# Layer 3 attention: stores of the next quad's rows issued ahead of this quad's bias loads, rows made four quads ahead

## The chip, the cores and the metric

The kernel runs on one core of one Trainium2 chip. The metric is the device time of one execution in microseconds (us). Before the change the median of 3 runs is 3405.09 us (3401.25 to 3412.91).

## The reference

The program is a stack of four layers, each with an attention-like mixer and a gated feed-forward part. The change touches only the mixer of layer 3: causal attention with relative position rows that are skewed, 16 heads of 8 values. The hidden state there is 4 sequences of 1024 tokens (the shapes in the function are overridden by its inputs).

```python
def srel_skew(x):
    b, h, n, _ = x.shape
    v = jnp.pad(x, ((0, 0), (0, 0), (0, 0), (1, 0)))
    return v.reshape(b, h, n + 1, n)[:, :, :n, :]
...
srel = srel_skew(jnp.einsum('bhnd,hmd->bhnm', qx, ex))
inv_dim = 1.0 / np.sqrt(d / NH)
qk = (jnp.einsum('bhnd,bhmd->bhnm', qx, kx) + srel) * inv_dim
mask = 1000000000.0 * jnp.triu(jnp.ones((n, n), dtype=x.dtype), 1)
atten = jax.nn.softmax(qk - mask, axis=-1)
out = jnp.einsum('bhnm,bhmd->bhnd', atten, vx).transpose(0, 2, 1, 3).reshape(b, n, d)
return out @ Wp.T + bp
```

What matters is `srel`: each query row gets a bias that is a row of products with the relative embedding, shifted by one more place for each query.

## The kernel before, in words

Each engine has its own instruction stream, written by its own generator, and the streams meet through semaphores. In the attention of layer 3 the work is cut into 512 units (`UNITS`). A unit is one head and one block of 128 queries. Four heads (`JG`) with the same block of queries are a quad, so there are 128 quads; the block index i runs from 0 to 7 (`NI`), and unit i works on (i + 1) * 128 keys, so the quads of a group of eight grow from small to large. Two groups are a pair.

The bias of a quad goes a long way round. TensorE makes its rows in banks 6 and 7 (`rel_pe`, L2543), ScalarE copies them to one of two row tiles (`rel_act`, L2552), and SyncE stores them with two DMAs to a scratch in device memory whose row pitch makes the skew (`rel_out_sp`, L2562 and L2563; 512 KB and 256 KB). SyncE then loads the skewed rows to one of three bias tiles with one DMA, or two for i of 3 and more (`rel_back_sp`, L2575 and L2574). For i of 2 and more GpSimd derives a further stretch of the bias from it, for i of 4 and more two (`rel_pool`, L2584 and L2586). VectorE then adds the bias to the scores in PSUM and takes the least value of each row (`weights_dve`, L2617), ScalarE takes the exponential (L2628), TensorE transposes the weights (L2640), ScalarE and VectorE copy them out of PSUM (L2655 and L2669), and TensorE multiplies them with the values (L2684).

All DMAs of the stage are issued by SyncE, in the order in which `attention_sp` writes them. For each quad it is: store the rows of this quad, in some quads six loads of the stacked queries and keys of the next pair (`stack_sp`, L2497; quads 4 to 7 of the first group of a pair, in seven pairs), then load the bias of this quad. A wait in that stream holds all that is written behind it. `rel_out_sp` waits for ScalarE's copy of the rows and for the load that last read the same scratch. `rel_back_sp` waits for the release of the bias tile by VectorE and GpSimd (three quads earlier, `R`) and for its own store to have landed. Each slot of the scratch and each bias tile is used again after three quads. `AHEAD` = 3 says how many quads ahead of the scores the rows are made: in `attention_pe` and `attention_act` the rows of quad q + 3 are made at the third unit of quad q, and the first three before the first unit. In the first group of all pairs but the last, the values of the next pair are made at quad 4 (`values_made_pe`, L2514).

## Time and profile before

| | us |
|---|---|
| median of 3 runs | 3405.09 |
| the profiled execution | 3411.51 |
| its span | 3409.5 |
| VectorE busy | 2557.3 (75%) |
| TensorE matmul busy | 2455.0 (72%) |
| ScalarE busy | 1631.6 (48%) |
| GpSimd busy | 520.9 (15%) |

The span is the time between the first and the last instruction of the profiled execution. Busy shares are means over stages with different limits; the stage of the change lies between about 2342 and 3311 us, which is 28% of the span. The granted clock of TensorE is 1.00 for 2.4 GHz and 0.50 for 1.2 GHz; a stretch between has parts at either level.

### The profile page before, as it was taken

What the parts mean: (1) busy time and instruction counts of PE and PEld (TensorE: products, weight loads), DVE (VectorE), ACT (ScalarE), POOL (GpSimd) and SP (SyncE); (2) the same over time, 40 slices, a digit from 0 to 9 for tenths busy, and PEclk for the clock granted to TensorE, in tenths of its full rate; (3) what the DMA queues carried; (4) which work ended last, traced back from release to release, by engine and by line L of the source; (5) the groups of instructions that cost most, each with busy time, mean ns of one, the idle gap of its engine ahead of it and who ended that gap; (6) DMA issues with size and microseconds to landing.
All of it is one profiled execution on the core that took longest, in us unless ns stands there. A gap on an engine that the chain in (4) does not pass through costs nothing.

```text
span 3409.5 us, 39747 instructions
## 1 busy us (share of the span) xinstructions
PE 2455.0 (72%) x13729; PEld 1328.0 (39%) x13729; DVE 2557.3 (75%) x5554; ACT 1631.6 (48%) x3182; POOL 520.9 (15%) x530
## 2 busy tenths in 40 slices
PE   3697967868678686796823079964777777877778
PEld 1333333333334333343302023323555555555554
DVE  3496999989999999898894757862656666666663
ACT  1345345353453533534323146653666666666652
POOL 0000303003021030210302000031222121221210
PEclk9698978979779787796765579976999999999999
DMA  2001101101101010110100041026777677777741
GB/s 69 2 24 36 38 30 27 32 22 33 35 26 34 22 31 26 30 34 19 37 11 26 23 118 38 1 87 169 214 207 214 202 216 207 201 210 219 205 146 50
DMA packets 312995, 286.88 MB, mean 84 GB/s; under 512 B 16504, under 2 KB 286474, under 8 KB 311226
## 3 DMA queue, kind: packets, MB, share of 16 engines
q1 hardware_dynamic: 312794, 284.34, 29.1%
q8 instruction: 108, 1.77, 0.2%
q14 instruction: 93, 0.76, 0.1%
HBM read 151.45 MB, written 124.45 MB: 81 GB/s over the span
## 4 chain that ended last, share of the span: by engine, by line
DVE 40%; PE 28%; ACT 14%; issue 13%; POOL 2%; DMA 2%; SPq 1%; DVEq 0%; POOLq 0%; ACTq 0%
DVE t L2617 4%; PE banks L2640 3%; PE banks L2684 3%; ACT t L2552 2%; DVE t L1017 2%; PE banks L2601 2%; DVE t L1169 2%; DVE t L952 2%; ACT L144 1%; POOL t L2584 1%; ACT t L1395 1%; DVE t L807 1%; DVE t L808 1%; DVE t L1704 1%; DVE t L1700 1%
## 5 line engine op out<-in xcount | busy, mean ns | idle before, releaser
L2640 PE MATMUL banks<-ident,t 128*128 128x128 f32 x2304 | 391.0, 290 | 132.5 <-ACT xT L2655 47.8
L2617 DVE CUSTOM_DVE_ANT_0 t<-banks,t 128x896 f32<-128x896 f32 (+7 forms) x512 | 381.4, 752 | 138.2 <-PE banks L2603 76.3
L2628 ACT ACTIVATE t<-t 128x896 f32<-128x896 f32 (+7 forms) x512 | 398.5, 779 | 175.6 <-DVE t L2617 175.1
L2640 PEld LDWEIGHTS banks<-ident,t 128*128 128x128 f32 x2304 | 259.9, 144 | 239.0 <-ACT xT L2655 63.8
L2584 POOL TENSOR_TENSOR t<-t 128x512 f32<-128x512 f32 x96 | 122.3, 1274 | 779.0 <-DMA t<-relative_scratch 697.3
L2601 PE MATMUL banks<-t 128*128 128x512 bf16 (+3 forms) x768 | 216.2, 337 | 10.2 <-DVE t L2617 10.1
L548 POOL TENSOR_TENSOR t<-t 128x512 f32<-128x512 f32 x28 | 48.1, 1718 | 914.0 <-ACT t L520 914.0
L1085 PE MATMUL banks<-t 128*128 128x512 f32 x256 | 143.3, 643 | 42.4 <-DVE t L1165 32.6
L1740 ACT ACTIVATE t<-t 128x16 f32<-128x16 f32 x256 | 82.5, 322 | 183.9 <-DVE t L1704 142.3
L1119 ACT ACTIVATE t<-banks 128x512 f32<-128x512 f32 x128 | 76.5, 597 | 191.3 <-PE banks L1085 191.1
L2669 DVE COPY xT<-banks 128x512 f32<-128x512 f32 (+1 forms) x192 | 123.7, 644 | 42.6 <-PE banks L2640 42.6
L1089 PE MATMUL banks<-t 128*128 128x512 f32 x256 | 141.3, 635 | 13.0 <-DVE t L1169 12.4
L144 ACT ACT_TABLE_LOAD x94 | 120.6, 1283 | 62.6 <-DMA t<-in_fu 17.6
L2669 DVE COPY t<-banks 128x512 f32<-128x512 f32 (+1 forms) x192 | 115.0, 599 | 45.5 <-PE banks L2640 45.5
L1099 PE MATMUL banks<-t 128*128 128x512 f32 x256 | 142.4, 639 | 1.4 <-DVE t L1169 1.4
L2753 DVE RECIPROCAL t<-banks 128x4 f32<-128x4 f32 x128 | 23.3, 182 | 158.1 <-PE banks L2688 156.8
L2552 ACT COPY t<-banks 128x1024 f32<-128x1024 f32 x128 | 127.3, 994 | 27.2 <-PE banks L2543 23.9
L422 PE MATMUL banks<-t 128*128 128x512 f32 x256 | 119.1, 610 | 2.5 <-DVE t L582 2.5
L2603 PE MATMUL banks<-t 128*128 128x128 bf16 x512 | 114.8, 224 | 0.0
L2684 PE MATMUL banks<-xT,t 128*32 128x128 f32 x2560 | 92.4, 295 | 22.6 <-ACT xT L2655 22.6
L2543 PE MATMUL banks<-t 128*128 128x256 bf16 x512 | 80.3, 281 | 30.4 <-DMA t<-cut_scratch 22.4
L1596 POOL COPY t<-t 128x256 f32<-128x256 f32 x8 | 4.1, 518 | 620.0 <-ACT t L1576 620.0
(452 smaller groups left out, 6076.4 us busy)
## 6 DMA issues: line engine op xcount, KB each, us to landing
relative_scratch<-t SPq DMA_DIRECT2D x128, 512.0 KB, 5.2
t<-relative_scratch SPq DMA_DIRECT2D x128, 512.0 KB, 4.4
relative_scratch<-t SPq DMA_DIRECT2D x128, 256.0 KB, 5.5
t<-in_wmoe SPq DMA_DIRECT2D x64, 384.0 KB, 3.0
t<-relative_scratch SPq DMA_DIRECT2D x80, 256.0 KB, 3.0
t<-cut_scratch SPq DMA_DIRECT2D x192, 64.0 KB
t<-t SPq DMA_DIRECT2D x16, 512.0 KB, 4.2
cut_scratch<-t SPq DMA_DIRECT2D x8, 768.0 KB, 3.5
```

What stands on the lines that cost most here:

```text
L144: self.nc.scalar.preload_act_table_set(name)
L1085: mm(bank(ps, E0), w[:, 0, j], x, start=True, stop=True).then_inc(*e.mark("gate", u, n))
L1089: mm(bank(ps, E0 + 1), w[:, 1, j], m.xs[:, x1 % 2], start=True, stop=True).then_inc(*e.mark("up", u, n))
L1099: mm(bank(ps, E0 + 2), w[:, 2, j], m.hid[:, (n - 1) % 2], start=(n == 1), stop=(n == 2 * E1)).then_inc(*e.mark("down", u, n - 1))
L2552: nc.scalar.copy(s.rows[quad % NR][:], k.ps[:, 6:8].rearrange("p b (j z) -> p (b j) z", j=2)).then_inc(*a.mark("rows", quad))
L2584: nc.gpsimd.tensor_tensor(s.bias[r][:, :, 5 * P:6 * P], s.bias[r][:, :, 7 * P:], rep(s.other[:], 1, JG), ALU.mult).then_inc(*g.mark())
L2601: nc.tensor.matmul(ps[:, b0 + lo // TB, 0:hi - lo], s.q[z][:, j8, 1 + i * P:1 + (i + 1) * P], s.k[z][:, j8 // 2, lo:hi], start=True, stop= ...
L2617: nc.vector.tensor_tensor_reduce(s.s[z][:, 0:n], ps[:, b0:b0 + 1 + i // 4, :].rearrange("p b n -> p (b n)")[:, 0:n], s.bias[r][:, j, WIDE ...
L2628: nc.scalar.activation(s.s[z][:, 0:n], s.s[z][:, 0:n], ACT.Exp, scale=-1.0, bias=s.least[:, z:z + 1]).then_inc(*a.mark("weights", u))
L2640: nc.tensor.transpose(ps[:, 4 + c % 2, (t - lo) * P:(t - lo + 1) * P], s.s[u % NS][:, t * P:(t + 1) * P], k.ident[:]).then_inc(*e.mark("tu ...
L2669: nc.vector.tensor_copy(s.pt[quad % 2][j][:, lo:hi].rearrange("p t n -> p (t n)"), bank(ps, 4 + CHUNK_BANKS[u, lo] % 2, (hi - lo) * P)).th ...
L2684: nc.tensor.matmul(ps[j * PAD:(j + 1) * PAD, 7, 0:P], s.v[n // 2 % 2][:, t, (n % 2) * JG + j], s.pt[quad % 2][j][:, t, :], start=(t == 0), ...
```

## The change

The rows are made four quads ahead (`AHEAD` = 4), the scratch has four slots (`RS` = 4), and SyncE issues the stores of quad q + 1 before the loads of quad q. There are still three bias tiles (`R`) and two row tiles (`NR`). The edit adds three lines to the file, so lines after it have numbers higher by three.

```diff
-R, NS, NR, AHEAD = 3, 3, 2, 3
+R, RS, NS, NR, AHEAD = 3, 4, 3, 2, 4
...
     if quad >= NR:
-        act.wait_ge(k.queue(f"rel_out{(quad - NR) % R}"), quad - NR)
+        act.wait_ge(k.queue(f"rel_out{(quad - NR) % RS}"), quad - NR)
...
 def rel_out_sp(k, s, quad):
-    sp, r, (e, a, v, g) = k.nc.sync, quad % R, att3_lines(k)
+    sp, r, (e, a, v, g) = k.nc.sync, quad % RS, att3_lines(k)
     out = k.queue(f"rel_out{r}")
     k.sp.wait_ge(a, "rows", quad)
-    if quad >= R:
-        k.sp.wait_ge(k.queue(f"rel_back{r}"), quad - R)
+    if quad >= RS:
+        k.sp.wait_ge(k.queue(f"rel_back{(quad - RS) % R}"), quad - RS)
...
-    k.sp.wait_ge(k.queue(f"rel_out{r}"), quad)
+    k.sp.wait_ge(k.queue(f"rel_out{quad % RS}"), quad)
     if i >= 3:
-        sp.dma_start(s.bias[r][:, :, 4 * P:5 * P], shifted(s, r, P)).then_inc(*back.mark())
-    sp.dma_start(s.bias[r][:, :, 6 * P:], shifted(s, r, REL)).then_inc(*back.mark(quad))
+        sp.dma_start(s.bias[r][:, :, 4 * P:5 * P], shifted(s, quad % RS, P)).then_inc(*back.mark())
+    sp.dma_start(s.bias[r][:, :, 6 * P:], shifted(s, quad % RS, REL)).then_inc(*back.mark(quad))
...
 def attention_sp(k, s, keep):
+
     stacking = None
+    rel_out_sp(k, s, 0)
     for quad in range(QUADS):
         m, step = divmod(quad, 2 * NI)
         if step == 4 and m + 1 < PAIRS:
             stacking = stack_sp(k, s, keep, m + 1)
-        rel_out_sp(k, s, quad)
+        if quad + 1 < QUADS:
+            rel_out_sp(k, s, quad + 1)
         if stacking:
             for _ in range(3):
                 next(stacking, None)
```

SyncE's stream from the load of quad 2 on, before the change. `rel_out2` and the like are the semaphores of the stores by slot, `rel_back` those of the loads by bias tile, `att3_act`, `att3_dve` and `att3_pool` those of the engines:

```order
175 L2575 DMA t<-relative_scratch 128x4x256 [waits rel_out2]
176 L2562 DMA relative_scratch<-t 128x4x256 [waits rel_back0,att3_act]
177 L2563 DMA relative_scratch<-t 128x4x128
178 L2574 DMA t<-relative_scratch 128x4x128 [waits rel_out0,att3_dve]
179 L2575 DMA t<-relative_scratch 128x4x256
180 L2562 DMA relative_scratch<-t 128x4x256 [waits rel_back1,att3_act]
181 L2563 DMA relative_scratch<-t 128x4x128
182 L2497 DMA t<-cut_scratch 8x4x1024 [waits made3_pool]
183 L2497 DMA t<-cut_scratch 8x4x1024 x5
184 L2574 DMA t<-relative_scratch 128x4x128 [waits rel_out1,att3_dve]
185 L2575 DMA t<-relative_scratch 128x4x256
```

Each load waits for the stores right ahead of it: row 178 for rows 176 and 177, row 184 for rows 180 and 181. The change takes them apart. The same place, from the load of quad 2 to the load of quad 4, after the change:

```order
177 L2575 DMA t<-relative_scratch 128x4x256 [waits rel_out2]
178 L2562 DMA relative_scratch<-t 128x4x256 [waits rel_back0,att3_act]
179 L2563 DMA relative_scratch<-t 128x4x128
180 L2574 DMA t<-relative_scratch 128x4x128 [waits rel_out3,att3_dve]
181 L2575 DMA t<-relative_scratch 128x4x256
182 L2562 DMA relative_scratch<-t 128x4x256 [waits rel_back1,att3_act]
183 L2563 DMA relative_scratch<-t 128x4x128
184 L2497 DMA t<-cut_scratch 8x4x1024 [waits made3_pool]
185 L2497 DMA t<-cut_scratch 8x4x1024 x5
186 L2574 DMA t<-relative_scratch 128x4x128 [waits rel_out0,att3_dve]
187 L2575 DMA t<-relative_scratch 128x4x256
```

The rows alternate as before, but rows 178 and 179 are now the stores of quad 4, not of quad 3, and row 180 waits for a store (`rel_out3`) that stands one load earlier, ahead of row 177. Before, row 178 waited for the store directly in front of it.

ScalarE's stream at the start of the stage, before the change (L2552 is the copy of a quad's rows, L2628 the exponential):

```order
1506 L2552 COPY t<-banks 128x1024 x3
1507 L2628 ACTIVATE t<-t 128x128 x2
1508 L2552 COPY t<-banks 128x1024
1509 L2628 ACTIVATE t<-t 128x128 x2
1510 L2655 COPY t<-banks 128x128
```

Three copies stand first, and the fourth comes after two exponentials. After the change it is four:

```order
1506 L2552 COPY t<-banks 128x1024 x4
1507 L2628 ACTIVATE t<-t 128x128 x2
1508 L2552 COPY t<-banks 128x1024
1509 L2628 ACTIVATE t<-t 128x128 x2
1510 L2655 COPY t<-banks 128x128
```

One more copy stands ahead of the first exponential, and each later one is of a quad one further ahead. In TensorE's stream the products L2543 move in the same way: 16 instead of 12 stand ahead of the first scores.

## Rows read from the trace of the kernel before

**Rows 1.** Windows, two stretches: start:end, length, busy us (instructions), granted clock, DMA share, GB/s

```profile
0.00:2341.70 2341.70, 1612.25 (x4615) 735.66 (x4615) 1898.54 (x3840) 961.30 (x1985) 319.81 (x370) 0.80 0.12 35
2341.70:3310.60 968.90, 761.87 (x8827) 553.07 (x8830) 622.35 (x1657) 642.38 (x1150) 201.12 (x160) 0.96 0.73 206
```

**Rows 2.** Waits of the stage, 2340 to 3310: total us, times, longest us

```profile
POOL t L2584 <- DMA t<-relative_scratch: 697.3, 88, 34.9
...
DVE t L2617 <- DMA t<-relative_scratch: 41.1, 2, 36.7
```

**Rows 3.** Waits of VectorE from 2412.2 to the stage's end

```profile
DVE t L2617 <- POOL t L2586: 10.5, 10, 2.1
```

**Rows 4.** Timeline of SyncE at the start: start us, us, what

```profile
2337.51 0.36 SPq L2575 DMA_DIRECT2D t<-relative_scratch  x1
...
2338.46 0.51 SPq L2563 DMA_DIRECT2D relative_scratch<-t  x1
2343.61 0.36 SPq L2575 DMA_DIRECT2D t<-relative_scratch  x1
...
2358.76 3.68 SPq L2497 DMA_DIRECT2D t<-cut_scratch  x6
```

**Rows 5.** Waits of SyncE's queue, 2340 to 3310

```profile
SPq L74 <- DMA relative_scratch<-t: 517.7, 124, 6.8
```

**Rows 6.** Line L2575, issue of the bias load to its landing

```profile
DMA to landing us min/median/max: 3.5/4.4/8.1
```

**Rows 7.** Timeline of VectorE, first units of quads 0 and 4

```profile
2341.68 0.29 DVE L2617 CUSTOM_DVE_ANT_0 t<-banks,t 128x128 f32<-128x128 f32 x1 [36.68 <-DMA t<-relative_scratch]
...
2374.22 0.82 DVE L2617 CUSTOM_DVE_ANT_0 t<-banks,t 128x640 f32<-128x640 f32 x1 [3.00 <-POOL t L2586]
```

**Rows 8.** Windows by group of eight quads, from its first L2617

```profile
2341.70:2412.20 70.50, 49.86 (x481) 35.45 (x482) 37.59 (x101) 39.41 (x70) 12.54 (x10) 0.82 0.84 217
2412.20:2470.00 57.80, 45.57 (x554) 32.92 (x553) 39.04 (x106) 40.20 (x73) 12.58 (x10) 1.00 0.70 205
2470.00:2533.80 63.80, 49.99 (x570) 36.53 (x569) 39.11 (x106) 40.79 (x74) 12.57 (x10) 0.95 0.79 209
2533.80:2594.90 61.10, 48.14 (x554) 34.82 (x553) 39.09 (x106) 40.30 (x73) 12.55 (x10) 0.94 0.67 197
2594.90:2654.60 59.70, 47.43 (x571) 34.85 (x570) 39.06 (x106) 40.70 (x74) 12.59 (x10) 1.00 0.81 224
...
2899.70:2958.50 58.80, 46.94 (x554) 33.94 (x553) 38.95 (x105) 40.20 (x73) 12.58 (x10) 0.97 0.70 202
...
3197.20:3254.50 57.30, 45.43 (x554) 33.01 (x553) 39.00 (x106) 40.24 (x73) 12.59 (x10) 1.00 0.71 207
3254.50:3310.60 56.10, 44.69 (x524) 32.20 (x525) 38.09 (x102) 36.37 (x67) 12.58 (x10) 0.94 0.51 151
...
2412.20:3254.50 842.30, 667.32 (x7826) 485.42 (x7825) 546.66 (x1458) 566.61 (x1015) 176.01 (x140) 0.97 0.73 209
```

**Rows 9.** Timelines of four engines: the bias of quad 12

```profile
2420.10 0.99 ACT L2552 COPY t<-banks 128x1024 f32<-128x1024 f32 x1
...
2421.12 0.36 SPq L2562 DMA_DIRECT2D relative_scratch<-t  x1
...
2425.76 0.74 SPq L2575 DMA_DIRECT2D t<-relative_scratch  x1
...
2432.07 1.27 POOL L2584 TENSOR_TENSOR t<-t 128x512 f32<-128x512 f32 x1 [7.47 <-DMA t<-relative_scratch]
...
2434.72 0.82 DVE L2617 CUSTOM_DVE_ANT_0 t<-banks,t 128x640 f32<-128x640 f32 x1 [0.47 <-POOL t L2586]
```

**Rows 10.** Timeline of TensorE: the same product in quad 11 and quad 27

```profile
2439.78 1.08 PE L2684 MATMUL banks<-xT,t 128*32 128x128 f32 x32
...
2562.80 1.94 PE L2684 MATMUL banks<-xT,t 128*32 128x128 f32 x32
```

**Rows 11.** Window of three us in which stacked loads are under way

```profile
2365.00:2368.00 3.00, 1.57 (x32) 1.04 (x29) 1.55 (x5) 2.38 (x4) 0.00 (x0) 1.00 1.10 137
```

More of the change, by code:

```diff
@@ L2857, in attention3_buffers @@
     nc, s = k.nc, Bag()
-    s.scratch = nc.dram_tensor("relative_scratch", (R, JG, P, QW), F32, kind="Internal").ap()
+    s.scratch = nc.dram_tensor("relative_scratch", (RS, JG, P, QW), F32, kind="Internal").ap()
     s.rel_d = nc.dram_tensor("rel_scratch", (3, P, REL), BF16, kind="Internal").ap()
```

## The prediction

> **What bounds the kernel now.** I read the windows first, to put a size on the stage. The attention of layer 3 takes 968.9 us of the 3409.5 us span, and nothing ahead of it is touched [rows 1]. What can be won lies in those 968.9 us. The waits of the stage come next. The largest is GpSimd's, 697.3 us for the bias loads [rows 2]. It is no price: GpSimd has 201 us of work in 969 us [rows 1], so it stands idle whatever is done. The reader should look at who waits for GpSimd and for the loads, and that is VectorE's L2617. It waits 41.1 us in two places for a load [rows 2], 36.7 of them at the very start, while the stage is being set up; and after the first group 10.5 us in 10 places for GpSimd's L2586 [rows 3]. So of the work after the first group the bias path is seen to stop VectorE for 10.5 us only. The rest is the loop of scores, exponential, transposition and copies between TensorE, ScalarE and VectorE, which the change leaves as it is.
>
> The first group is another matter. Its eight quads take 70.5 us, and other groups 56.1 to 63.8 us [rows 8]. There no lead has been built, and SyncE's stream sets the pace: a load at 2337.51, the next store right behind it, its second DMA at 2338.46, and then nothing until the next load at 2343.61, because that load waits for the store directly in front of it [rows 4]. That is 6.1 us a quad, of which some 4.6 us are the wait. Over the stage this wait adds up to 517.7 us in 124 places [rows 5].
>
> The windows by group give the price of a quiet group. Groups at clock 1.00 with the bias in time take 57.8 and 57.3 us [rows 8]. The first group of a pair also makes the next pair's values and brings its stacked loads; the one at clock 1.00 takes 59.7 us. The others are longer, up to 63.8 us at 0.95 and 61.1 us at 0.94 [rows 8]. Where VectorE waits for GpSimd, it waits at quad 4, the first that needs both GpSimd operations. TensorE then often falls from 2.4 to 1.2 GHz for some us: the same 32 products take 1.94 us instead of 1.08 us [rows 10]. This is how a wait of about 1.5 us turns into a group that is 3.4 us longer (61.1 less 57.7).
>
> **The change, part by part.** *The order of stores and loads.* The load of quad q now waits for a store that was issued one load earlier. In quad 12 the old order ran like this [rows 9]: rows copied 2420.10 to 2421.09, stores from 2421.12, load at 2425.76, GpSimd at 2432.07, ready two operations of 1.27 us later at 2434.6, and VectorE at 2434.72 after a wait of 0.47 us. With the change the copy at 2420.10 is that of quad 13, as rows are made one quad earlier. Its stores take about 1 us to issue, and the loads of quad 12 can follow at 2422.1, as their bias tile was released by the last L2617 of quad 9, at about 2420.9 by VectorE's timeline, their own store having landed long before. That is 3.7 us earlier. The load now finds the stores of quad 13 ahead of it on the same engines. A load takes 3.5 to 8.1 us to land, 4.4 in the middle [rows 6]. I let it take 2.5 us longer: GpSimd starts at 2422.1 + 6.3 + 2.5 = 2430.9 and is done at 2433.4, 1.3 us ahead of need. From both sides: no longer at all (3.8 us ahead), or the full 3.7 us between the middle and the longest landing (0.1 us ahead). The wait of this group goes at either end.
>
> In quads 4 to 7 of the first group of a pair six stacked loads lie between the stores and the bias load, 3.68 us of issue for the cheapest batch [rows 4]. They lie there before and after. Quad 4 gains only what SyncE was behind, its best case being that of the group of 59.7 us. So these groups can come to 59.7 us but not to 57.8.
>
> *The sum.* (a) First group: from 70.5 to 59.7 us, the quiet group with the same work, is 10.8 us. Quad 4 now starts at 2374.22, 32.5 us after the first unit [rows 7], against 22.5 us in the second group (2434.72 less 2412.2, rows 8 and 9), so the place of this gain is the first four quads. The stores of quad 1 now go ahead of the first load, which VectorE is waiting for. Their issue falls into SyncE's idle time, but their transfer may push the landing; I charge 1 us of the at most 3.7 us. Net 9.8 us, bounds 6 and 13. (b) Groups 1 to 14 take 842.3 us [rows 8]. A group with the bias in time is not always at clock 1.00: one takes 58.8 us at 0.97 [rows 8], and VectorE's timeline has no wait for GpSimd in it. I therefore price a quiet group at 0.3 to 0.8 us above the best: seven second groups of pairs at 58.3, six first groups with new values at 60.5, and the last first group, which has none, at 57.6. That is 408.1 + 363.0 + 57.6 = 828.7 us, a gain of 13.6. Lower bound: nothing but part of the waits of 10.5 us goes, say 5; upper bound: all at the best, 7 x 57.6 + 6 x 59.7 + 57.3 = 818.7, a gain of 23.6. (c) The last group, 56.1 us at 0.94 [rows 8] with a wait of 1.2 us by the timeline: 2.6 us, bounds 1 and 3.4. (d) The fourth batch of rows ahead of the first unit costs ScalarE 0.99 us, the length of the copy in rows 9, and TensorE four products. Both stand idle there until the first bias has landed, so nothing, or 1 us if the copy has to wait for the store of quad 1 beyond that. (e) The number of DMAs, copies and products is the same; the fourth scratch slot costs nothing. Sum: 9.8 + 13.6 + 2.6 = 26.0 us.
>
> The profiled execution took 3411.5 us, 6.4 us above the median of the runs. From it the sum gives 3385.5; from the median 3379.1. As some of the 6.4 us may be the very waits that go, I take 3382, 0.7% below the median of 3405.1. A difference of 0.3%, 10.2 us, is about what can be told from no change.
>
> **A rule that speaks against it.** The bias load of quad 12 landed in about 6 us with only its own, finished, store ahead of it [rows 9]. The Trainium skill ("DMA: Bandwidth & Descriptors", Queues, rings and completion order) says that a DMA's semaphore increment is an ordered write: it lands only after every earlier write of that DMA engine, across its queues. By that rule a load's completion would now also wait for the writes of the next quad's stores, which before had all been awaited. No row of this trace shows a load behind an unfinished store. With it the load would take the longer of the two ends above and the gain at quad 4 shrinks to almost nothing; without it the shorter. The second rival says what would follow at worst.
>
> **The rivals.** *Nothing to be told (15%).* Only the first group gets shorter, and not fully, since the 16 DMA engines are nearly full there (share 0.84, rows 8) and stay so with a lead to build; TensorE's clock falls at quad 4 as often as before, because idle time that lies in the loop brings it down too. For it speaks the group of 0.97 without a wait. Against it, the groups with waits of 1.5 us and more are all at 0.95 or below, as the two of 63.8 and 61.1 us [rows 8]. Time: 6 us from the first group and 3 elsewhere, 3396.
>
> *Loads behind stores (5%), slower.* Place: quads 4 to 6 of the seven first groups of pairs. While stacked loads are under way the engines are at a share of 1.10 and move 137 GB/s only [rows 11], against 205 GB/s in a quiet group. If the next quad's 768 KB then pass ahead of the bias load, they take 768 / 205 = 3.7 us more, quad 4 is late by about 3 us, and at 3.4 us of loss for 1.5 us of wait each such group loses 7 us: 7 x 7 = 49 us, less the 10.5 us that these groups lose already and the 16 us won in the others, which is 22 us slower, 3427. It decides from the point where the middle landing of these loads passes about 9 us from issue. Against it: the stores are issued ahead of the six stacked loads, 3.7 us and more before the bias load, so most of their bytes are through.
>
> *All goes quiet (15%).* TensorE keeps 2.4 GHz throughout since no wait breaks its work: (a) 12, (b) 23.6, (c) 3.4, together 39 us, 3366. For it: the two groups that take 57.3 and 57.8 us. Against: the 58.8 at 0.97.
>
> *The change does not take hold (under 3%, within "nothing to be told").* If the rows of quad q + 1 were late, the load of quad q would hang behind them. ScalarE makes them at the third unit of quad q - 3, before the bias tile for quad q is released at that quad's end, so the release stays the last condition.
>
> **How the numbers follow.** The forecast case has 65%, with 3372 to 3392 as its own range; all quiet 15%, nothing to be told 15%, loads behind stores 5%. The range for 8 in 10 goes from 3365, which takes in the quiet case, to 3399, which takes in the other. Faster by over 0.3% (below 3394.9): the forecast, all quiet, and a little of the third, 0.81. Within 0.3%: 0.14. Slower (above 3415.3): 0.05.
>
> **What the profile after will show.** In SyncE's waits the 517.7 us for stores shrink to well under half, and waits for VectorE's release and ScalarE's rows take their place. The first group takes about 60 us, and its quad 4 comes about 22 to 24 us after the first unit. VectorE's wait for L2586 after the first group goes from 10.5 us to under 3. Groups stand at 57.3 to 61 us. The middle landing of L2575 rises from 4.4 to between 5 and 8 us. The first L2617 comes not more than 3.7 us later than now. I am wrong if the first group still takes over 66 us, if the landing passes 9 us, or if the groups with a clock below 1.00 are as many as before while no wait for GpSimd is left.

## The result, and the profile after

The changed kernel takes 3395.59 us (median of 20 runs, 3387.86 to 3410.04), the kernel before 3407.07 us in the same comparison (20 runs, 3392.16 to 3417.19). The ratio is 0.9967, with a 95% interval of 0.9955 to 0.9979. That is 11.5 us or 0.3% faster. The forecast was 3382 us, 23 us below the median then known and 26.0 us by its sum: the direction and the range held, the size was about half of the one and under half of the other.

The span of the profiled execution is 3391.4 us against 3409.5. Of these 18.1 us, 6.6 lie ahead of the first L2617 of the attention (2335.1 us against 2341.7), where the change touches nothing but the setup of the first rows, so they can't be booked to it. (The profiles of this document begin the attention anywhere between 2330.3 and 2342.9 us.) The stage itself, from the first to the last L2617, is what to compare. Windows of the changed kernel, as in [rows 1] and [rows 8], first the groups 1 to 14 together and the whole stage, then single groups (start:end, length, busy us by PE, PEld, DVE, ACT and POOL, granted clock, DMA share, GB/s):

```profile
2396.30:3240.90 844.60, 661.95 (x7756) 486.86 (x7825) 547.34 (x1457) 566.33 (x1015) 175.72 (x140) 0.97 0.77 208
2335.10:3292.50 957.40, 748.44 (x8740) 550.12 (x8824) 622.70 (x1657) 640.86 (x1149) 200.85 (x160) 0.97 0.77 208
...
2335.10:2396.30 61.20, 44.88 (x476) 33.22 (x482) 37.38 (x100) 39.17 (x70) 12.53 (x10) 0.92 0.99 251
2396.30:2455.10 58.80, 46.47 (x549) 34.07 (x553) 39.03 (x105) 40.27 (x73) 12.55 (x10) 0.97 0.67 201
2455.10:2518.70 63.60, 48.37 (x565) 35.96 (x569) 39.27 (x105) 40.77 (x74) 12.54 (x10) 0.97 0.91 212
...
3058.60:3123.60 65.00, 49.47 (x566) 36.56 (x570) 39.40 (x106) 40.80 (x74) 12.54 (x10) 0.95 0.90 207
...
3240.90:3292.50 51.60, 41.61 (x512) 30.05 (x519) 37.98 (x102) 35.36 (x66) 12.59 (x10) 1.00 0.48 147
```

The stage went from 968.9 to 957.4 us, 11.5 us less, which is the difference of the medians too. The reader is to see where it came from: the first group 70.5 to 61.2 us (9.3 less), the last 56.1 to 51.6 us (4.5 less), and the fourteen groups between from 842.3 to 844.6 us. There nothing was won. The DMA share in the third group rose from 0.79 to 0.91.

SyncE's queue no longer stands behind its own stores. Where [rows 5] had 517.7 us, the same view has 15.2, and waits for the rows of ScalarE are the largest now (226.6 us in this one row; it names L2655, the copy that starts as the copy of the rows ends):

```profile
SPq L2562 <- ACT t L2655: 226.6, 51, 7.2
...
SPq L74 <- DMA relative_scratch<-t: 15.2, 9, 2.4
```

But VectorE's wait for GpSimd after the first group, which was 10.5 us [rows 3], did not go. It moved. All 9 of these waits now lie in the first groups of pairs, 8 of them at quads 5 to 7:

```profile
DVE t L2617 <- POOL t L2586: 13.7, 9, 3.7
```

The timeline of SyncE at quads 20 and 21, the first of such a group with stacked loads, shows how close things follow now. The first row is the load of quad 20, the next two are the stores of quad 22, the last two the loads of quad 21:

```profile
2469.03 0.50 SPq L2575 DMA_DIRECT2D t<-relative_scratch  x1
2469.63 0.44 SPq L2562 DMA_DIRECT2D relative_scratch<-t  x1
2470.12 0.53 SPq L2563 DMA_DIRECT2D relative_scratch<-t  x1
2470.69 5.19 SPq L2497 DMA_DIRECT2D t<-cut_scratch  x6
2475.99 0.38 SPq L2574 DMA_DIRECT2D t<-relative_scratch  x1
2476.41 1.49 SPq L2575 DMA_DIRECT2D t<-relative_scratch  x1
```

Here is the GpSimd operation that waits for the load issued at 2476.41:

```profile
2486.89 1.27 POOL L2584 TENSOR_TENSOR t<-t 128x512 f32<-128x512 f32 x1 [7.94 <-DMA t<-relative_scratch]
```

10.5 us pass from the issue of this load to the operation. Issue to landing of the bias loads (L2575, min/median/max), first of the whole changed kernel, then of its quads 20 to 24 (2468 to 2500):

```profile
DMA to landing us min/median/max: 3.6/5.1/11.6
...
DMA to landing us min/median/max: 7.4/10.1/10.4
```

The second store of quad 22, issued at 2470.12, lands 8.7 us later, at 2478.84, so it is still under way when the load of quad 21 is issued. In the kernel before, the loads of quads 20 to 23 landed like this (2486 to 2520):

```profile
DMA to landing us min/median/max: 5.3/5.8/6.8
```

### The profile page after: what moved, and what is told of

Read it like the earlier page. It is cut to its first block, busy times and chain, and to the rows that moved or that the text cites. A ratio compares the mean times of both kernels' runs of the same rounds, so it can differ in the third digit from the quotient of the medians.

```text
span 3391.4 us, 39659 instructions
## 1 busy us (share of the span) xinstructions
PE 2436.2 (72%) x13641; PEld 1325.4 (39%) x13729; DVE 2558.5 (75%) x5554; ACT 1630.7 (48%) x3182; POOL 520.7 (15%) x530
## 4 chain that ended last, share of the span: by engine, by line
DVE 40%; PE 29%; ACT 15%; issue 10%; DMA 2%; SPq 2%; POOL 2%; DVEq 0%; POOLq 0%; ACTq 0%
PE banks L2640 4%; PE banks L2684 4%; DVE t L2617 3%; ACT t L2552 3%; DVE t L1017 2%; DVE t L1169 2%; ACT L144 1%; PE banks L2601 1%; DVE t L952 1%; DVE t L807 1%; DVE t L1700 1%; DVE t L1704 1%; PE banks L1085 1%; DVE t L808 1%; ACT t L1395 1%
## 5 line engine op out<-in xcount | busy, mean ns | idle before, releaser
L2617 DVE CUSTOM_DVE_ANT_0 t<-banks,t 128x896 f32<-128x896 f32 (+7 forms) x512 | 381.7, 753 | 133.3 <-PE banks L2603 73.5
L2628 ACT ACTIVATE t<-t 128x896 f32<-128x896 f32 (+7 forms) x512 | 398.5, 779 | 168.5 <-DVE t L2617 167.9
L2601 PE MATMUL banks<-t 128*128 128x512 bf16 (+3 forms) x688 | 192.9, 327 | 5.6 <-issue 1.7
L1089 PE MATMUL banks<-t 128*128 128x512 f32 x256 | 143.4, 644 | 10.6 <-DVE t L1169 10.1
L2552 ACT COPY t<-banks 128x1024 f32<-128x1024 f32 x128 | 127.2, 994 | 29.4 <-PE banks L2543 24.2
L2684 PE MATMUL banks<-xT,t 128*32 128x128 f32 x2560 | 90.1, 290 | 22.5 <-ACT xT L2655 22.2
L2543 PE MATMUL banks<-t 128*128 128x256 bf16 x512 | 80.0, 280 | 32.6 <-DMA t<-cut_scratch 22.7
```

Of the source, the lines that this page charges most:

```text
L1089: mm(bank(ps, E0 + 1), w[:, 1, j], m.xs[:, x1 % 2], start=True, stop=True).then_inc(*e.mark("up", u, n))
L2552: nc.scalar.copy(s.rows[quad % NR][:], k.ps[:, 6:8].rearrange("p b (j z) -> p (b j) z", j=2)).then_inc(*a.mark("rows", quad))
L2601: nc.tensor.matmul(ps[:, b0 + lo // TB, 0:hi - lo], s.q[z][:, j8, 1 + i * P:1 + (i + 1) * P], s.k[z][:, j8 // 2, lo:hi], start=True, stop= ...
L2617: nc.vector.tensor_tensor_reduce(s.s[z][:, 0:n], ps[:, b0:b0 + 1 + i // 4, :].rearrange("p b n -> p (b n)")[:, 0:n], s.bias[r][:, j, WIDE ...
L2628: nc.scalar.activation(s.s[z][:, 0:n], s.s[z][:, 0:n], ACT.Exp, scale=-1.0, bias=s.least[:, z:z + 1]).then_inc(*a.mark("weights", u))
L2684: nc.tensor.matmul(ps[j * PAD:(j + 1) * PAD, 7, 0:P], s.v[n // 2 % 2][:, t, (n % 2) * JG + j], s.pt[quad % 2][j][:, t, :], start=(t == 0), ...
```

## The experiments

"Stage" is the time from the first to the last L2617, "waits" VectorE's wait for GpSimd after the first group, both from the one profiled execution of each kernel. The profile of e3 is of its fastest execution, 3370.26 us with a median of 3379.48, so its stage is shorter than is usual for it. Ratios are to the kernel before in the same comparison. Each run is told in one of the parts below.

| kernel | stage | groups 1 to 14 | waits | ratio to before (95%) |
|---|---|---|---|---|
| before | 968.9 | 842.3 | 10.5 | 1 |
| changed | 957.4 | 844.6 | 13.7 | 0.9967 (0.9955 to 0.9979) |
| e1 changed, no stacked loads | 944.1 | 832.8 | 0 | 0.9945 (0.9925 to 0.9965) |
| e2 before, no stacked loads | 952.1 | 829.3 | 5.4 | 0.9978 (0.9960 to 0.9995) |
| e3 changed, stacked loads last | 936.0 | 825.4 | 0 | 0.9934 (0.9910 to 0.9958) |
| e4 changed, stacked loads last and spread | 944.3 | 833.0 | 0 | 0.9958 (0.9945 to 0.9972) |
| e5 before, rows four ahead | 1004.7 | 875.6 | 0 | 1.0082 (1.0051 to 1.0112) |
| e6 changed, rows three ahead | 1014.6 | 891.9 | 50.0 | 1.0139 (1.0118 to 1.0160) |
| e7 e3 with ScalarE's copies swapped | 895.1 | 786.3 | 0 | 0.9771 (0.9754 to 0.9789) |
| e8 before, stacked loads last | 1032.4 | 906.3 | 54.0 | 1.0187 (1.0162 to 1.0211) |
| e9 e3, swapped in quad 4 | 919.5 | 808.4 | 0 | 0.9859 (0.9839 to 0.9879) |
| e10 e3, swapped in quads 5 to 7 | 895.1 | 786.8 | 0 | 0.9776 (0.9761 to 0.9791) |
| e11 changed, swapped | 930.5 | 821.2 | 23.8 | 0.9888 (0.9860 to 0.9915) |
| e12 before, swapped | 949.6 | 829.2 | 29.2 | 0.9939 (0.9924 to 0.9954) |

Three theories were on the table. A: in quads 4 to 7 of the first group of a pair the next quad's stores, the stacked loads and the bias load get in each other's way. B: the store ahead of the load does it, stacked loads or not. C: TensorE's clock alone keeps the groups long.

### Without the stacked loads (e1, e2)

```diff
-    z = n // 2 % 2
-    pe.wait_ge(k.queue("stacked"), n // 2)
+    z = 0
+    pe.wait_ge(k.queue("stacked"), 0)
...
-        if step == 4 and m + 1 < PAIRS:
-            stacking = stack_sp(k, s, keep, m + 1)
```

Both kernels leave out the queries and keys of seven of the eight pairs, and use those of the first pair in their place (`z = 0`, also for the scores).

> The changed kernel without the stacked loads inside the attention (L2497, 168 of 192): queries and keys of the first pair stand in for those of the other seven, so this part of the computation is wrong and its time is read as a bound. Theory A (in quads 4 to 7 of the first group of a pair the next quad's stores, six stacked loads and the bias load crowd the DMA engines, and bias loads land 10 us after their issue): all groups with new values come to 59.7 to 60.8 us instead of 60.6 to 65.0, the first group to about 57 to 59 instead of 61.2, VectorE's wait for L2586 after the first group falls from 13.7 us to under 1, the longest landing of L2575 from 11.6 to under 8; the whole is 15 to 20 us shorter than the changed kernel. Theory B (it is the store ahead of the load, stacked or not): the waits stay over 8 us and the groups at 62 us and more. Theory C (TensorE's clock alone): the groups stay at the same clock, 0.95 to 0.97, and at over 62 us.

> The kernel before the change without the stacked loads inside the attention, the same part left out as in the first run. It is the partner of that run: the two differ by the change alone. Theory A: here the change brings what was forecast, so this run is 18 to 28 us longer than the changed kernel without stacked loads. Theory C (quiet groups fall to 1.2 GHz at quad 4 whatever is waited for): the change is worth only its first group, 9 to 12 us. Theory B: under 12 us too, with waits for L2586 left in the changed one.

Measured: e1 3382.52 us, e2 3395.38 us. Two windows of e1, a first and a second group of a pair, and its group 14:

```profile
2454.10:2515.00 60.90, 48.66 (x565) 35.93 (x569) 39.07 (x105) 40.80 (x74) 12.53 (x10) 0.97 0.65 195
2515.00:2573.60 58.60, 46.47 (x549) 33.73 (x553) 38.95 (x105) 40.18 (x73) 12.56 (x10) 0.97 0.67 203
...
3171.00:3228.30 57.30, 45.18 (x550) 33.02 (x554) 39.01 (x106) 40.24 (x73) 12.58 (x10) 1.00 0.69 208
```

With the stacked loads gone no wait for the bias is left and the longest landing is 6.4 us, as A had it and against B. The first groups of pairs take 60.9 us each, where the changed kernel has 60.6 to 65.0. The stage is 13.3 us shorter than the changed kernel's, not 15 to 20, and the ratios (0.9945 and 0.9967, with intervals that overlap) say 7.5 us. But the pair of runs misses A's second number: e1 is only 12.9 us below e2 by the medians and 8.0 us by the stages, not 18 to 28. e2's groups 1 to 14 take 829.3 us with waits of 5.4 us, and e1's take 832.8 us with none. Thirteen of e1's fourteen groups have the clock at 0.97; of e2's, seven stand at 1.00. So C holds as well: taking the waits away does not make a group quiet. And the stacked loads are not all that kept the change small: without them it is worth 12.9 us by the medians, with them 11.5.

### The place of the stacked loads (e3, e4)

```diff
         if quad + 1 < QUADS:
             rel_out_sp(k, s, quad + 1)
+        rel_back_sp(k, s, quad)
         if stacking:
             for _ in range(3):
                 next(stacking, None)
-        rel_back_sp(k, s, quad)
```

e4 has `range(2 - quad % 2)` in the same place.

> The changed kernel with the six stacked loads of a quad issued behind its bias load instead of ahead of it. If what hurts is that the bias load stands behind its own quad's stacked loads, the landing of quads 4 to 7 of the first groups falls from 10 us to 5 to 7, the waits for L2586 to under 3 us, and these groups to about 60.5 us, 12 us less in all. If the DMA engines are simply full over the four quads (Theory A as throughput), quad 4 gets better but quads 5 to 7 still stand behind the stacked loads of the quad before: waits of 5 to 10 us stay and the gain is 3 to 6 us.

> The changed kernel with the stacked loads behind the bias load and spread over eight quads (4 and 2 of them in turn, quads 4 to 11 of the pair) instead of six in each of four. Theory A as throughput: half the stacked bytes a quad, so the loads land within 6 to 7 us, waits for L2586 after the first group fall under 2 us, the groups with new values come to 59.7 to 60.8 us and the whole is 10 to 15 us faster than the changed kernel, about 22 us faster than before. Theory B or C: no change against the changed kernel, within 3 us.

Measured: e3 3379.48 us, e4 3386.87 us, before 3401.23 us in this comparison. Neither has a wait for the bias after the first group. The loads of L2575 in e3, quads 20 to 24 (2460 to 2490):

```profile
DMA to landing us min/median/max: 4.6/7.2/8.4
```

7.2 us where the changed kernel has 10.1. The load is also issued earlier. The same place in SyncE's timeline of e3, from the load of quad 20 over a store of quad 22 to the load of quad 21:

```profile
2460.43 0.93 SPq L2575 DMA_DIRECT2D t<-relative_scratch  x1
2461.41 2.47 SPq L2497 DMA_DIRECT2D t<-cut_scratch  x6
...
2464.41 0.51 SPq L2563 DMA_DIRECT2D relative_scratch<-t  x1
...
2466.14 0.69 SPq L2575 DMA_DIRECT2D t<-relative_scratch  x1
```

The load of quad 21 is issued 16.7 us after the group's first L2617 (2449.4), in the changed kernel 21.3 us after it (2476.41 less 2455.1). Issuing the six stacked loads holds SyncE for 5.19 us there, with the bias load behind them. The same bytes flow in the same four quads; only the six stacked loads stand behind the bias load of their quad, not in front. So, with the next quad's stores ahead of the load in both kernels, it is the place of the six in the queue that let quads 5 to 7 fall behind, by a later issue and a longer landing. That is the first of the two outcomes expected for e3, with 12 us less in all: it is 11 us by the ratios (0.9934 and 0.9967) and 21.4 us by the two stages. The outcome expected if the engines were simply full over the four quads (waits of 5 to 10 us left) did not come. Two windows of e3, first groups of pairs that differ in the clock alone:

```profile
2449.40:2509.80 60.40, 48.35 (x565) 36.02 (x569) 39.05 (x105) 40.79 (x74) 12.56 (x10) 0.97 0.75 223
...
2568.40:2627.80 59.40, 47.21 (x565) 34.89 (x570) 39.03 (x106) 40.74 (x74) 12.56 (x10) 1.00 0.75 227
```

Spreading the loads over eight quads (e4) brings no more. Its stage is 8.3 us longer than e3's with no wait in either; six of e3's groups 1 to 14 stand at clock 1.00 and one of e4's. Against the changed kernel e4 is 13.1 us shorter by the stage but only 3 us by the ratios (0.9958 and 0.9967), where 10 to 15 us were expected; its groups with new values take 60.9 us, just above the 59.7 to 60.8 us that were expected. So what the waits cost over many executions is known only roughly, as 3 to 11 us (e4, e1 and e3 by the ratios); that they go is plain in each profile.

### One half of the change alone (e5, e6), and the stacked loads last without it (e8)

```diff
# e5, against the kernel before
-R, NS, NR, AHEAD = 3, 3, 2, 3
+R, NS, NR, AHEAD = 3, 3, 2, 4
# e6, against the changed kernel
-R, RS, NS, NR, AHEAD = 3, 4, 3, 2, 4
+R, RS, NS, NR, AHEAD = 3, 4, 3, 2, 3
```

e8 is the kernel before with the diff of e3's place of the stacked loads, its own stores left ahead of the load.

> The kernel before with rows made four quads ahead (AHEAD = 4) and nothing else: SyncE's order and the three scratch slots stay. A bias load still waits for the store issued right before it. If the order of SyncE's stream is what shortened the first group, this one stays at 68 to 71 us there, and the whole within 4 us of before; SyncE's waits for stores stay near 500 us. If it was the early rows, the first group falls to 62 us or less and VectorE's wait for L2586 after it from 10.5 to under 5 us.

> The changed kernel with rows made three quads ahead as before (AHEAD = 3): only SyncE's order and the scratch slots are new. The bias load of quad q then stands behind the stores of quad q + 1, whose rows are made at the third unit of quad q - 2. By that the load of quad 4 comes about one quad later than in the changed kernel: waits for GpSimd of 15 to 40 us after the first group and groups of 61 to 64 us, the whole 5 to 25 us slower than the changed kernel. The rival, that the early rows do nothing: within 3 us of the changed kernel.

> The kernel before with the six stacked loads behind the bias load of their quad. There the stacked loads had run while SyncE waited for the store anyway, so moving them lengthens SyncE's turn by their issue, 3.7 to 4.8 us in 28 quads. If the stacked loads' place matters only where loads follow each other closely, this is no faster than before, or up to 5 us slower. If their place matters by itself, it gains as in the third run: groups with new values 1 to 2 us shorter, 8 us or more in all.

Measured: e5 3438.37 us, e6 3458.43 us, e8 3475.71 us, before 3409.99 us. All three are slower than before, e5 by 0.8%, e6 by 1.4% and e8 by 1.9%. None of the three expectations had that right in size: e5 was to be within 4 us of before with a first group of 68 to 71 us (75.3), e6 to wait 15 to 40 us and e8 to be at most 5 us slower.

e5 has no wait for the bias after the first group. Its price is on ScalarE, whose copy of the rows for four quads ahead needs the row tile that the store of two quads ahead still reads; with the old order that store is issued late. Waits of ScalarE in e5:

```profile
ACT t L2628 <- DVE t L2617: 154.1, 211, 2.0
ACT t L2736 <- PE banks L2684: 123.8, 119, 2.4
ACT t L2552 <- DMA relative_scratch<-t: 48.3, 25, 5.3
```

The third row is new: in the kernel before there is one such wait, of 1.9 us. What stands behind that copy on ScalarE, the copies of transposed weights, TensorE waits for (its L2684 62.3 us for L2655 after 2400 us, 36.5 us in the kernel before after 2412 us). So the early rows need the early stores. The other way round, e6: a bias load now stands behind stores whose rows are not yet made, and SyncE waits for ScalarE. Waits of SyncE in e6:

```profile
SPq L2562 <- ACT t L2655: 319.3, 62, 10.2
SPq L2562 <- ACT t L2552: 167.9, 31, 6.5
```

VectorE's waits for the bias are 50.0 us. The two halves of the change cost 28 and 48 us apart and gain 11.5 together (the four scratch slots go with the second half).

e8 says that the place of the stacked loads is no good or bad by itself. With the old order the bias load waits for the store ahead of it, and that store now stands behind six stacked loads. SyncE's turn in this timeline of e8 is 11.2 us, of which 7.6 us pass from the issue of the second store to that of the first load:

```profile
2496.31 0.50 SPq L2575 DMA_DIRECT2D t<-relative_scratch  x1
2496.86 2.11 SPq L2497 DMA_DIRECT2D t<-cut_scratch  x6
2499.07 0.38 SPq L2562 DMA_DIRECT2D relative_scratch<-t  x1
2499.50 0.51 SPq L2563 DMA_DIRECT2D relative_scratch<-t  x1
2507.11 0.36 SPq L2574 DMA_DIRECT2D t<-relative_scratch  x1
2507.51 0.51 SPq L2575 DMA_DIRECT2D t<-relative_scratch  x1
```

What is behind six stacked loads is late, be it the bias load (the changed kernel) or the store it waits for (e8). In e3 it is a store that nothing waits for soon. Half of e8's loss lies in the second groups of pairs, 448.5 us instead of 416.3, which have no stacked loads but start without a lead: there the load of quad 4 goes out 20.1 us after the group's first L2617 instead of 15.0.

### ScalarE's copies in quad 4, and the clock (e7, e9, e10)

TensorE's timeline of the changed kernel in quad 12, where VectorE has waited for nothing (2.5 us of lead), shows the clock fall from 2.4 to 1.2 GHz:

```profile
2422.78 0.33 PE L2640 MATMUL banks<-ident,t 128*128 128x128 f32 x1 [2.07 <-ACT xT L2655]
...
2423.37 1.93 PE L2684 MATMUL banks<-xT,t 128*32 128x128 f32 x32
```

TensorE stood idle for 2.07 us until ScalarE's L2655, and that copy had stood behind the copy of rows, L2552 (0.99 us). The 32 products behind it take 1.93 us, where they take 1.08 us at 2.4 GHz [rows 10]. The three runs put L2655 of a step ahead of L2552, in all quads (e7), in quad 4 of a group (e9) or in quads 5 to 7 (e10).

```diff
 # attention_act; e9 and e10 do it where u // JG % NI == 4, or >= 5
+        if 3 <= u < UNITS + 3:
+            turn_act(k, s, u - 3)
         if u % JG == 2 and u // JG + AHEAD < QUADS:
             rel_act(k, s, u // JG + AHEAD)
-        if 3 <= u < UNITS + 3:
-            turn_act(k, s, u - 3)
```

> The third run's kernel (stacked loads behind the bias load), and in ScalarE's stream the copy of transposed weights (L2655) of a step ahead of the copy of rows (L2552) of the same step. In quad 4 TensorE stands idle for 2.07 us until L2655 is done, and right after that its clock falls to 1.2 GHz in most groups. If this idle time brings the clock down, it shrinks to about 1.2 us, quad 4 to quad 5 takes 7.0 to 7.7 us in all groups instead of 9.2, groups stand at 57 and 59 us at clock 1.00 and the whole is 8 to 15 us faster than the third run. If the clock falls by something else, intervals of 9 us stay and the time is within 3 us of the third run, or longer where the rows now hold TensorE's values product.

> The third run's kernel (stacked loads behind the bias load), with ScalarE's L2655 ahead of L2552 only in the fifth quad of each group (i = 4). It splits the seventh run's gain. Clock theory (TensorE's idle time in quad 4 brings it to 1.2 GHz): quad 4 to quad 5 takes 7.1 us in every group instead of 7.7 (quiet) or 9.2 (clock down), the clock is 1.00 in nearly all groups, and they stand at 56.6 and 58.7 us; against the third run 9 us for the order itself (0.6 us in each of 16 groups) and 9 to 14 us for the clock. Order theory (only the copy's place counts, the clock falls anyhow): 9 us in all and groups at 0.97 as many as before.

> The third run's kernel with L2655 ahead of L2552 only in the last three quads of each group (i = 5 to 7), the complement of the run before. Clock theory: quad 4 to quad 5 stays at 9.2 us in half the groups or more, with clock 0.97; quads 5, 6 and 7 take 7.6, 8.4 and 9.0 us instead of 8.3, 9.3 and 9.9, so about 2.5 us a group, 40 us in all at most, less the dips that stay. Order theory: the same 2.5 us a group, and no difference in how often the clock falls between this run and the run before.

Measured: e7 3334.67 us, e9 3355.95 us, e10 3329.58 us, against 3409.99, 3407.73 and 3407.73 us before. TensorE's timeline of e9 at the same place, quad 12:

```profile
2413.68 0.33 PE L2640 MATMUL banks<-ident,t 128*128 128x128 f32 x1 [1.16 <-ACT xT L2655]
...
2414.59 1.08 PE L2684 MATMUL banks<-xT,t 128*32 128x128 f32 x32 [0.26 <-ACT t L2552]
```

The idle time shrank by 0.9 us and the 32 products took 1.08 us, at 2.4 GHz. In e9 quad 4 to quad 5 takes 7.1 us in all groups but the last, where e3 has 7.7 in seven of its sixteen and 8.8 to 9.3 in eight. Its stage is 16.5 us shorter than e3's; 0.6 us in 16 groups is 9.6 for the order itself, and the rest is the clock. That is as the clock theory had it, but for two first groups of pairs, where the drop came one quad earlier (9.5 us from quad 3 to quad 4 instead of 8.2). e10 is not: quad 4 was left alone, and yet its interval is 7.7 us in most groups. Quad 28 of e10 has the same idle time as quad 12 above, and the products behind it stay at 2.4 GHz:

```profile
2529.48 0.33 PE L2640 MATMUL banks<-ident,t 128*128 128x128 f32 x1 [2.07 <-ACT xT L2655]
...
2530.06 1.08 PE L2684 MATMUL banks<-xT,t 128*32 128x128 f32 x32
```

The drop moved one quad forward in five of the first groups of pairs (9.2 to 9.4 us from quad 3 to quad 4 instead of 8.2) and is gone in six of the seven second groups. So the idle time in quad 4 is not the one cause: it is 2.07 us in every group of e3 and e10 from 1 to 14, and the clock falls behind it in eight of e3's and two of e10's. Shortening it removed the drop there. What decides in the other groups is not shown.

e7 gained far more than expected, 40.9 us of stage over e3 where 8 to 15 us were. Quads 5, 6 and 7 take 7.6, 8.4 and 9.0 us instead of 8.3, 9.3 and 9.9 in every group but the last. In the large quads the 0.99 us copy in front of L2655 was on the loop that bounds them. e10 has the same stage as e7: e7 gains 0.6 us in quad 4 but loses 0.7 us in quad 0 (7.2 for 6.5) and 0.1 us in each of quads 1 to 3. A group of each, second groups of pairs:

```profile
2394.60:2449.70 55.10, 45.16 (x549) 33.15 (x553) 38.97 (x106) 40.36 (x73) 12.59 (x10) 1.00 0.69 215
```

```profile
2503.00:2557.70 54.70, 45.35 (x554) 32.99 (x553) 38.94 (x106) 40.21 (x73) 12.57 (x10) 1.00 0.71 217
```

e10 has the lowest median of all, 3329.58 us, 2.2% below before (0.9776, 0.9761 to 0.9791); e7 has the lowest ratio (0.9771), and the two intervals overlap: they can't be told apart.

### The change in the faster loop (e11, e12)

e11 and e12 are the changed kernel and the kernel before, each with the diff of e7.

> The changed kernel as it is (stacked loads ahead of the bias load) with L2655 ahead of L2552. If the stacked loads in front of the bias load are a cost of their own, it stays in this faster loop: waits for L2586 of 15 to 40 us, as need comes earlier, and 20 to 40 us slower than the seventh run. If the seventh run owes all to ScalarE's order, within 5 us of it.

> The kernel before with L2655 ahead of L2552. Its SyncE stream has a turn of 6 to 10 us a quad and no lead to spare at quad 4, so in the faster loop VectorE's waits for the bias rise from 10.5 to 25 us or more and the gain is 5 to 25 us against before, where the seventh run has 75. If the bias path did not matter, it would gain 45 us as the seventh run did over the third.

Measured: e11 3368.98 us, e12 3386.93 us, before 3407.73 us. Both came as expected. VectorE's waits for the bias after the first group:

```profile
DVE t L2617 <- POOL t L2586: 23.8, 13, 3.7
```

```profile
DVE t L2617 <- POOL t L2586: 26.3, 17, 3.4
DVE t L2617 <- POOL t L2584: 2.9, 4, 2.0
```

The first fence is e11, the second e12. With need coming earlier, the change is worth 19.1 us of stage (949.6 to 930.5) and the place of the stacked loads 35.4 us more (930.5 to 895.1, e7). Read the other way, the swap of ScalarE's copies is worth 19.3 us in the kernel before, 26.9 us in the changed kernel and 40.9 us in e3.

## Why the prediction was right or wrong, by its steps

**First group (a): right.** 9.3 us were won, 9.8 forecast. Quad 4's first L2617 came at 2358.2 us, 23.1 us after the first one, where 22 to 24 was said. The 1 us that was charged for the start is there too: from the first store's issue to the first L2617 it is 9.1 us instead of 8.0, by the timelines. TensorE and VectorE at the start of the changed kernel, then the landing of the first bias load, first of the changed kernel and then of the kernel before:

```profile
2331.88 0.31 PE L2601 MATMUL banks<-t 128*128 128x128 bf16 x1
...
2334.66 0.31 PE L2601 MATMUL banks<-t 128*128 128x128 bf16 x1
2335.06 0.29 DVE L2617 CUSTOM_DVE_ANT_0 t<-banks,t 128x128 f32<-128x128 f32 x1 [38.00 <-PE banks L2601]
```

```profile
DMA to landing us min/median/max: 5.0/5.0/5.0
...
DMA to landing us min/median/max: 4.0/4.0/4.0
```

The load takes 1.0 us longer with the stores of quad 1 ahead of it, and the first L2617 starts 0.17 us after it has landed, in both kernels. The wait names L2601, but the L2601 at 2334.66 makes the scores of the third unit; those of the first, which this L2617 needs, started at 2331.88. So the push on the landing came true and (d) came out at nothing.

**Last group (c): right in direction, undersized.** 4.5 us won, 2.6 forecast; the bound was 3.4. Part of it is luck: the clock stayed at 1.00 in this execution (51.6 us), while e1 and e4, which have no wait either, take 53.2 us at 0.97.

**Groups 1 to 14 (b): wrong, and this is the term that failed.** Forecast 828.7 us and a gain of 13.6, measured 844.6 us and a loss of 2.3. It splits in three:

| groups 1 to 14 | before | forecast | measured |
|---|---|---|---|
| seven second groups of pairs | 416.3 | 408.1 | 409.7 |
| six first groups, new values and stacked loads | 368.7 | 363.0 | 376.3 |
| group 14, neither | 57.3 | 57.6 | 58.6 |

The step that failed is the term "six first groups with new values at 60.5", and under it the step "Quad 4 gains only what SyncE was behind", by which these groups could come to 59.7 us: they came to 62.7 us on average. I had taken over the load's time to GpSimd at quad 4 from the kernel before and had not followed quads 5 to 7, where load, next stores and stacked loads follow each other every 7.4 to 10.4 us. The load of quad 21 took 10.5 us to its GpSimd operation. The bias load of the sixth quad of these six groups (i = 5), in us after the group's first L2617, as a mean:

| | issued | landed |
|---|---|---|
| before | 24.3 | 29.7 |
| changed | 21.1 | 31.3 |
| e3 | 16.8 | 24.4 |

With the change the load is issued 3.2 us earlier and lands 1.6 us later. With the stacked loads behind the bias load both come earlier. Of the 13.3 us by which these six groups miss the forecast, e1 gives back 10.9 (365.4 us for the same six) with the clock down in all of them. e3 gives back 15.0 (361.3 us), by the place of the stacked loads alone, with no other edit; some of that is the clock, which stayed up in two of the six.

The price of a quiet group was nearly right, on a reading that was half wrong. The second groups of pairs stand at 58.7 or 58.8 us, six of them at clock 0.97, and one at 57.3. In [rows 8] I had read 57.8 as the group without disturbance and the fallen clock as the trace of a wait, and had allowed 0.3 to 0.8 us for the one group at 0.97 without a wait. e1 and e4 have no wait at all and the clock is at 0.97 in thirteen of fourteen groups. The waits of 0.4 to 0.5 us ahead of quad 4 in two groups of the kernel before went along with a clock that stayed up. "A wait of about 1.5 us turns into a group 3.4 us longer" counted a drop that comes without the wait too: against 58.7 us, a group with the drop and no wait, the 61.1 us are 2.4 us longer, the wait and 0.9 us.

Two readings of the working were off. VectorE's need in quad 12 was at 2434.25, before its wait of 0.47 us, so the forecast case was 0.8 us ahead of it, not 1.3, and the far end (3.7 us earlier, 3.7 us longer) left the wait as it was. Measured, GpSimd was ready 2.5 us ahead: the load of quad 12 took 6.0 us to land, no longer than before (6.2). And 3.68 us is not the cheapest batch of stacked loads; in the kernel before the cheapest took 2.2 us to issue and the middle one 3.6, in the changed kernel the middle one 5.2.

**The second rival** named the right mechanism in the right place, and put it at 5%. Its point of decision was a middle landing of 9 us in quads with stacked loads, and 10.1 us was measured. Its price was too high: 7.6 us lost in these six groups against before, not 49. What spoke against it did not hold either: the stores were not through. In quads 5 to 7 of these groups the second store lands 1.9 to 3.3 us after the issue of the load behind it. But the stores alone do not make the load late. The middle landing in the last four quads of these groups is 5.5 us with the stacked loads ahead and all stores landed (before), 5.1 us with the stores ahead and no stacked loads (e1), 9.1 us with both ahead (changed) and 6.8 us with the six behind the load of their quad (e3).

**The third case, "all goes quiet",** fell with the clock. "Nothing to be told" came closest in time (3396) with a first group that gained 9.3 instead of 6.

**The rule on ordered completion.** In the second groups of pairs, where no stacked loads are about, the loads of the last four quads land 5.0 us after issue in the middle instead of 4.5 us, and in quads 12 to 15 alone 5.5 instead of 4.5 us. Where I had allowed 2.5 us more it is 0.5 to 1.0 us. When they are issued, the next quad's stores right ahead are still under way for another 1.0 to 3.4 us. The Trainium skill ("DMA: Bandwidth & Descriptors", Queues, rings and completion order) lets a completion land only after all earlier writes of its engine. The trace agrees: no bias load of the changed kernel lands less than 1.2 us after the last store ahead of it. The runs don't tell this ordering from the transfer time of the same bytes.

**What the profile was to show.** SyncE's waits for stores shrank to 15.2 us, as said. The middle landing rose to 5.1 us, as said, and hid the 10.1 us of the crowded quads; it was the maximum of 11.6 us that told (quad 8, right behind them). Waits for L2586 were to be under 3 us and are 13.7, and groups were to stand at 57.3 to 61 us and reach 65.0. Of the three signs of being wrong, the landing over 9 us came in the crowded quads. The third was to be a clock that is down in as many groups with no wait left: it is down in twelve of groups 1 to 14, in ten before, though waits are left.

**On the clock.** In the changed kernel TensorE's clock falls in quad 12 right behind an idle time of 2.07 us, with no wait of VectorE for the bias about, and e9, with 1.16 us there, has no drop at this place. The Trainium skill ("TensorE: Matmul & The Clock Gate", What's actually happening) says that the throttled clock is the default and that activity releases it. The trace agrees so far that the falls come with idle time of TensorE and not with VectorE's waits. That this one idle time decides is refuted by e10, and which of several does in a given group stays open.

## What to carry to other kernels

When one in-order queue feeds the critical loop, list for each transfer what stands ahead of it in the queue after the edit, over the busiest stretch, not the first item of it: the same stacked loads cost the six groups 11 to 15 us ahead of the bias load and nothing to be seen behind it, and behind it in the old order they cost the kernel 66 us. Two edits that look independent can each be a loss alone (0.8% and 1.4%) and a gain together; price the buffer that each frees or holds. And look at what a copy of no hurry stands in front of on its own engine: moving one 0.99 us copy behind another shortened the stage by 19 us in the kernel before, 27 us in the changed kernel and 41 us in e3, where the change studied here brought 11.5.

## What the runs showed of the hardware that I had not expected

TensorE's clock can fall in an evenly running loop in which VectorE never waits for the bias, group after group at the same place: e4 has 9.0 to 9.3 us from quad 4 to quad 5 in thirteen of its groups 1 to 14, 7.7 us where the clock stays up. The same idle time of 2.07 us stands there in groups where the clock falls and where it doesn't (e3, e10).

Six loads of 64 KB ahead of a load of 512 KB push its landing from 6.8 to 9.1 us in the middle (the last four quads of six groups, e3 against the changed kernel). They are 384 KB, by an estimate 1.9 us at the 205 GB/s of a quiet group. They also hold the queue that issues them: SyncE needs 5.2 us in the middle to issue six in the changed kernel and 3.3 us in e3, and in the changed kernel the bias load goes out that much later.
